# Second mixing product in units of one PSUM bank, with the rounds reordered and the relus split two and two

**Profile.** How to read it: one execution, slowest core, us unless ns; L and a number is a source line. 1 busy time by engine, 2 the same in 40 slices (tenths; PEclk the granted TensorE clock), 3 DMA queues, 4 the chain that set the end, 5 groups by cost and what they waited for, 6 DMA issues and landing times.

```text
span 1063.6 us, 18218 instructions
## 1 busy us (share of the span) xinstructions
PE 866.7 (81%) x7144; PEld 475.3 (45%) x7144; DVE 537.4 (51%) x776; ACT 411.8 (39%) x637; POOL 114.4 (11%) x195
## 2 busy tenths in 40 slices
PE   2788888899899783799999998888788878788843
PEld 1445545655665562363444443344344334344421
DVE  1144523244234352268677656566656566655631
ACT  1244434244345221144344433354344444434421
POOL 3022213022213210000010001100000000000001
PEclk8799979699799766899999999899899899989986
DMA  8796775468735955489334154225364448446464
GB/s 270 275 306 195 216 250 176 156 170 229 251 84 158 277 167 169 169 205 210 112 89 125 50 161 138 73 75 150 91 215 153 131 125 271 138 140 217 111 208 142
DMA packets 112933, 182.12 MB, mean 171 GB/s; under 512 B 21045, under 2 KB 98537, under 8 KB 111050
## 3 DMA queue, kind: packets, MB, share of 16 engines
q1 hardware_dynamic: 92530, 139.09, 44.3%
q0 software_dynamic: 17312, 39.41, 11.5%
q10 hardware_dynamic: 3008, 2.46, 0.9%
HBM read 101.60 MB, written 77.07 MB: 168 GB/s over the span
## 4 chain that ended last, share of the span: by engine, by line
PE 61%; DMA 11%; DVE 10%; ACT 9%; issue 4%; SPq 3%; ACTq 2%; POOL 1%; DVEq 0%
PE psum L993 12%; PE psum L1003 8%; PE psum L1034 8%; PE psum L1113 6%; PE psum L1089 6%; PE psum L1073 6%; PE psum L1046 5%; PE psum L1100 3%; DMA RG<-rows_along_h 3%; DVE RA L1466 3%; ACT RA L1290 3%; PE psum L977 2%; DVE RX L1466 2%; PE psum L982 2%; ACT RA L1284 2%
## 5 line engine op out<-in xcount | busy, mean ns | idle before, releaser
L1276 ACT ACTIVATE RD<-psum 128x384 f32<-128x384 f32 (+3 forms) x122 | 71.4, 585 | 124.8 <-PE psum L1034 43.1
L1034 PE MATMUL psum<-RD,const 64*128 64x384 f32 (+1 forms) x640 | 104.4, 437 | 6.1 <-DVE RD L1418 2.5
L906 POOL DMA_DIRECT2D spectrum<-RA x120 | 71.4, 601 | 306.0 <-DVE RA L1443 211.0
L1418 DVE COPY RD<-psum 128x384 f32<-128x384 f32 (+2 forms) x162 | 67.9, 443 | 67.7 <-PE psum L1034 55.6
L1284 ACT ACTIVATE RA<-psum,RW 112x448 f32<-112x448 f32 (+1 forms) x120 | 64.7, 611 | 90.0 <-PE psum L993 87.3
L1003 PE MATMUL psum<-RA,RW 112*32 112x448 f32 (+1 forms) x960 | 95.0, 529 | 2.1 <-ACT RA L1284 2.1
L1466 DVE SCALAR_TENSOR_TENSOR RA<-psum,RA 128x1344 f32<-128x1344 f32 (+1 forms) x30 | 44.3, 1477 | 90.8 <-ACT RA L1290 90.8
L1034 PEld LDWEIGHTS psum<-RD,const 64*128 64x128 f32 x640 | 62.3, 193 | 49.3 <-issue 27.7
L1276 ACT ACTIVATE RA<-psum 128x384 f32<-128x384 f32 (+2 forms) x72 | 48.1, 702 | 86.1 <-PE psum L982 61.2
L1073 PE MATMUL psum<-RG,RA 96*128 96x448 f32 (+3 forms) x160 | 64.1, 546 | 21.2 <-DMA RA<-fwd_c 21.2
L1046 PE MATMUL psum<-const,RG 128*96 128x66 f32 x512 | 62.6, 302 | 20.9 <-DMA RG<-rows_along_h 14.5
(11 more groups left out here) (109 smaller groups left out, 1177.8 us busy)
## 6 DMA issues: line engine op xcount, KB each, us to landing
RG<-rows_along_h SPq DMA_DIRECT2D x7, 3072.0 KB, 11.2
RX<-x SPq DMA_DIRECT2D x16, 768.0 KB, 7.8
rows_along_h<-RD SPq DMA_DIRECT2D x84, 144.0 KB, 3.0
rows_along_w<-RX SPq DMA_DIRECT2D x54, 192.0 KB, 4.0
rows_along_h<-RD SPq DMA_DIRECT2D x56, 168.0 KB, 2.9
out<-RA POOLq DMA_DIRECT2D x12, 768.0 KB, 6.7
RX<-spectrum SPq DMA_DIRECT2D x24, 336.0 KB
RX<-rows_along_w SPq DMA_DIRECT2D x12, 576.0 KB, 5.2
```

Source lines behind the costliest of these rows:

```text
L906: pool.dma_start(dst, by_chunk(modes_a(s))[rows, j]).then_inc(modes_stored[s % A_SLOTS], 16)
L1034: mm = nc.tensor.matmul(dst, matrices[a][rows], d[rows, ms[0]:ms[-1] + 1, a], start=a == 0, stop=a == 1)
L1276: return nc.scalar.activation(dst, src, ACT.Copy)
L1418: return nc.vector.tensor_copy(dst, src)
```

**Starting point.**

| | before |
|---|---|
| median of three runs | 1062.28 us (1054.16 to 1070.97) |
| the profiled execution | 1065.55 us, its span 1063.6 us |
| busy, PE | 866.7 us (81%), 7144 matmuls |
| busy, DVE | 537.4 us (51%), 776 instructions |
| busy, ACT | 411.8 us (39%), 637 instructions |
| DMA | mean 171 GB/s |

**Reference program.**

```python
def _L0_conv_ref(x, w1, b1, w2, b2):
    xs = jnp.fft.rfft2(xf32, axes=(1, 2))          # 33 x 64 modes of 384 channels
    ...
    o1r = relu(einsum('bxyhi,hio->bxyho', xr, w1[0]) - einsum('bxyhi,hio->bxyho', xi, w1[1]) + b1[0])
    o1i = relu(einsum('bxyhi,hio->bxyho', xi, w1[0]) + einsum('bxyhi,hio->bxyho', xr, w1[1]) + b1[1])
    o2r = einsum('bxyho,hoi->bxyhi', o1r, w2[0]) - einsum('bxyho,hoi->bxyhi', o1i, w2[1]) + b2[0]
    o2i = einsum('bxyho,hoi->bxyhi', o1i, w2[0]) + einsum('bxyho,hoi->bxyhi', o1r, w2[1]) + b2[1]
    ...
    out_c = softshrink(zr, LAMBDA) + 1j * softshrink(zi, LAMBDA)
    out = jnp.fft.irfft2(out_c, s=(H, W), axes=(1, 2))
    return out.astype(dtype) + bias                 # bias is x
```

**Patch.** Each second mixing product (S4, 4L2, 4L3) becomes three units of one bank each; ACT, DVE and the semaphores handle each by itself, and the add follows the third. S2 becomes two units. A wait for PSUM banks is now on the last count, per engine, at which a bank of the unit was last read. ACT takes two relus of a first product and DVE two, where it was three and one. In stage A a quad's S4 is one round later than before, TA and 5A are one round earlier, there is one round less, and S1 of later passes and 6A of passes 0 and 1 are spread over four rounds. In stage C, TC comes before 4L3 and 6C, and the join J is listed in the order by itself, between the two 5C units. The starting rounds of some loads and stores follow.

```diff
-ACT_BLOCKS = 3
+ACT_BLOCKS = 2
-A_ROUNDS, C_ROUNDS = QUADS + 4, QUADS + 3
+A_ROUNDS, C_ROUNDS = QUADS + 3, QUADS + 3
 def first_transform_round(p):
-    return 1 if p == 1 else 6 if p == 2 else 11
+    return 5 * p - 5
 def flip_round(p):
-    return 5 * p + 10
+    return 5 * p + (9 if p < PASSES - 2 else 10)
+def flip_rate(p):
+    return 2 if p < PASSES - 2 else 4
 def order():
     for r in range(A_ROUNDS):
-        S2(r); TA(r-3); 6A: 4 units of a pass; PR; S3(r-1); S1: 4 units; 5A(r-4); S4(r-1); CF(0) in the last two rounds
+        S2M(r); 6A: flip_rate units; S4(r-2, j) for 3 j; S2R(r); S1: 2 units; S3(r-1); PR; 5A(r-3); TA(r-2)
     for r in range(C_ROUNDS):
...
         if 0 <= r - 3 < QUADS:
-            o += [("5C", r - 3, 0), ("5C", r - 3, 1)]
+            o += [("5C", r - 3, 0)]
+        if r + 1 < QUADS:
+            o += [("J", r + 1)]
+        if 0 <= r - 3 < QUADS:
+            o += [("5C", r - 3, 1)]
         if r < QUADS:
-            o += [("4L2", r)]
-        if 0 <= r - 1 < QUADS:
-            o += [("4L3", r - 1)]
+            o += [("4L2", r, j) for j in range(CHUNKS)]
+        if 0 <= r - 2 < QUADS:
+            o += [("TC", r - 2)]
         for p in range(PASSES - 1):
             if 0 <= r - last_inverse_round(p) < S1_UNITS // 2:
                 o += [("6C", p, 2 * (r - last_inverse_round(p)) + v) for v in range(2)]
-        if 0 <= r - 2 < QUADS:
-            o += [("TC", r - 2)]
+        if 0 <= r - 1 < QUADS:
+            o += [("4L3", r - 1, j) for j in range(CHUNKS)]
 class Plan:
...
+    MINIMUM = (("act", ()), ("vec", (0,)))
+    BLOCKS = tuple(("act" if b < ACT_BLOCKS else "vec", (b,)) for b in range(PASS_B))
...
-            self.before[key] = sorted({owner[b] for b in self.banks[key] if b in owner}, key=self.unit.get)
-            for b in self.banks[key]:
-                owner[b] = key
+            self.before[key] = {e: max(last[b][e] for b in banks if e in last[b])
+                                for e in ("act", "vec") if any(e in last[b] for b in banks)}
+            for engine, emptied in copies:
+                done[engine] += 1
+                (self.act if engine == "act" else self.vec)[key] = done[engine]
+                for b in emptied:
+                    last[banks[b]] = {engine: done[engine]}
 @block.tensor
             def take(key):
-                for before in plan.before[key]:
-                    wait_emptied(pe, before)
+                before = plan.before[key]
+                if "vec" in before:
+                    pe.wait_ge(vec_emptied, before["vec"])
+                if "act" in before:
+                    pe.wait_ge(act_emptied, before["act"])
...
-            def mix_second(key, layer, s, slot, first):
+            def mix_second(key, layer, slot, first):
+                _, s, j = key
                 half, n = s // PASS_GROUPS % 2, modes_of(s) * H
-                bank = take(key)
-                wait_emptied(pe, first)
-                for j in range(CHUNKS):
-                    for b in range(PASS_B):
-                        mm = nc.tensor.matmul(bank[b * CHUNK:(b + 1) * CHUNK, j * BANK:j * BANK + n],
-                                              w4[layer][0:ROWS, PASS_B * half + b, j], hidden(slot)[:, b, 0:n],
-                                              start=True, stop=True)
+                to, = take(key)
+                if j == 0:
+                    wait_emptied(pe, first)
+                for b in range(PASS_B):
+                    mm = nc.tensor.matmul(to[b * CHUNK:(b + 1) * CHUNK, 0:n], w4[layer][0:ROWS, PASS_B * half + b, j],
+                                          hidden(slot)[:, b, 0:n], start=True, stop=True)
                 mm.then_inc(filled, 1)
 @block.vector
-            def shrink(key, s, slot):
-                dst, src = o_views(key, s, slot)
+            def shrink(key, slot):
+                dst, src = o_views(key, slot)
                 vec.wait_ge(act_emptied, plan.act[key])
                 nc.vector.scalar_tensor_tensor(out=dst, in0=src, scalar=LAMBDA / 64 if key[0] == "S4" else LAMBDA, in1=dst,
                                                op0=ALU.add, op1=ALU.min).then_inc(vec_emptied, 1)
...
                 elif stage == "4L2":
-                    _, s = key
-                    shrink(key, s, 0)
+                    _, s, j = key
+                    shrink(key, 0)
+                    if j < CHUNKS - 1:
+                        continue
                     vec.wait_ge(vec_emptied, plan.vec[key])
                     add_to(modes_c(s), shrunk(0, s), edges_of(s), 0.5)
```

More of the change, by code:

```diff
@@ L116, in first_transform_round, with flips @@
 def first_transform_round(p):
-    return 1 if p == 1 else 6 if p == 2 else 11
+    return 5 * p - 5
 def flip_round(p):
-    return 5 * p + 10
+    return 5 * p + (9 if p < PASSES - 2 else 10)
+def flip_rate(p):
+    return 2 if p < PASSES - 2 else 4
 def last_inverse_round(p):
     return 5 * p + 9
+def flips(r):
+    found = []
+    for p in range(PASSES - 1):
+        v = flip_rate(p) * (r - flip_round(p))
+        if 0 <= v < PASS_PAIRS * FLIP_UNITS:
+            found += [("6A", p, (v + i) // FLIP_UNITS, (v + i) % FLIP_UNITS) for i in range(flip_rate(p))]
+    return found
 def order():
@@ L131, in order @@
         if r < QUADS:
[L132 to L137, removed]
+            o += [("S2M", r)]
+        o += flips(r)
+        if 0 <= r - 2 < QUADS:
+            o += [("S4", r - 2, j) for j in range(CHUNKS)]
+        if r < QUADS:
+            o += [("S2R", r)]
+        for p in range(1, PASSES):
+            v = 2 * (r - first_transform_round(p))
+            if 0 <= v < S1_UNITS:
+                o += [("S1", p, v), ("S1", p, v + 1)]
+        if 0 <= r - 1 < QUADS:
+            o += [("S3", r - 1)]
         if r == PREP_ROUND:
             o += [("PR",)]
-        if 0 <= r - 1 < QUADS:
[L141 to L151, removed]
+        if 0 <= r - 3 < QUADS:
+            o += [("5A", r - 3, 0), ("5A", r - 3, 1)]
+        if 0 <= r - 2 < QUADS:
+            o += [("TA", r - 2)]
+    o += [("CF", z, h) for z in range(2) for h in range(2)]
     for h in range(2):
@@ L170, in order @@
             o += [("CI", z - 2, 1)]
+            if z == ITEMS - 2:
+                o += [("J", 0)]
         o += [("H2", z, 1)]
@@ L200, in __init__ @@
+    TOGETHER = {"S2M", "S2R", "TA", "TC", "PR", "H1", "H2"}
     def __init__(self):
         self.order = order()
-        self.unit = {key: n for n, key in enumerate(self.order)}
-        self.vec, self.act, v, a = {}, {}, 0, 0
-        self.banks, self.before, owner, at = {}, {}, {}, 0
+        self.unit, self.vec, self.act, self.banks, self.before = {}, {}, {}, {}, {}
+        done, at = {"act": 0, "vec": 0}, 0
+        last = [{} for _ in range(ALL_BANKS)]
         for key in self.order:
[L206 to L213, removed]
+            if key[0] == "J":
+                continue
+            self.unit[key] = len(self.unit)
+            copies = self.EMPTIED[key[0]]
+            n = 1 + max(b for _, banks in copies for b in banks)
+            if at + n > ALL_BANKS and key[0] in self.TOGETHER:
@@ L214, in __init__ @@
                 at = 0
-            self.banks[key] = [(at + i) % ALL_BANKS for i in range(n)]
+            banks = [(at + i) % ALL_BANKS for i in range(n)]
             at = (at + n) % ALL_BANKS
-            self.before[key] = sorted({owner[b] for b in self.banks[key] if b in owner}, key=self.unit.get)
-            for b in self.banks[key]:
-                owner[b] = key
+            self.banks[key] = banks
+            self.before[key] = {e: max(last[b][e] for b in banks if e in last[b])
+                                for e in ("act", "vec") if any(e in last[b] for b in banks)}
@@ L631, in c_updates @@
         def c_updates():
-            counts, k = {("J", 0): QUADS + 1}, QUADS + 1
-            for r in range(QUADS + 1):
-                if r + 1 < QUADS:
+            counts, k = {}, QUADS
+            for key in plan.order:
+                name = {"J": "J", "4L2": "L2", "4L3": "L3"}.get(key[0])
+                if name and key[-1] == (CHUNKS - 1 if name != "J" else key[1]):
                     k += 1
[L636 to L642, removed]
+                    counts[name, key[1]] = k
             return counts
@@ L787, in _ @@
                 for p in range(1, PASSES):
[L788 to L793, removed]
+                    k = r - first_transform_round(p)
+                    if 0 <= k < X_PARTS:
+                        store_stage(p, k, 4)
+                        if p + 1 < PASSES:
+                            load_x(p + 1, k)
+                if 1 <= r and r + 2 < QUADS:
+                    wait_filled(sp, ("S2R", r + 2 - BM_SLOTS))
+                    load_bm(r + 2)
+                if 0 <= r - 3 < QUADS:
                     for part in range(2):
-                        wait_emptied(sp, ("5A", r - 4, part))
-                    store_turned(r - 4)
```

(68 more changed lines are left out.)

130 lines of the change are left out of this document (64 added, 66 removed).

**Estimate beforehand.** PE was taken to bound stages A and C, with gaps that cap the gain. From 1062 us, 34 us of stage C's waits and 12 us in stage A were subtracted, giving 1016 us, range 985 to 1050.

**After the run.** The edit saved 8.8% of the run time.

The changed kernel takes 966.45 us (median of four runs, 962.25 to 968.95) against 1062.12 us before (median of four); the ratio is 0.9118, 95% interval 0.9054 to 0.9182.

A forecast was written before the change was run, and what follows sets the result against it.

The forecast's parts named there:

- PE bounds stage C with gaps: Stages A and C: PE bounds both, with gaps; from 700 to 1000 us it is busy 247.5 us and idle 52.5.
- the gaps come from banks held by the long minimum: Stage C: PE waits for modes not updated or banks still held; waits ending with DVE's minimum are 18.5 and 10.3 us.
- 1.6 us less between a product's end and its banks' release: Stage C, 40 products: one-bank units take about 1.6 us off each tail, which was 2.93 us of relu and minimum.
- some 34 us of stage C's gaps close: Stage C: 28.8 us of waits on the minimum almost whole, plus part of 8.2 us on inverse-transform copies; about 34 us.
- the gaps cap the gain: Stage C: the shortened tails and relus save more than PE's gaps hold, so the gaps limit the gain.
- stage A gives 12 us of closed gaps: Stage A: one round less and flips spread out give 12 us; longest wait kind on ACT 6.6 us, DMA-ended waits stay.
- DVE pays up to 71 us and stays under PE: DVE: 1.2 us more for each of 60 products, 71 us in all, 47 in stage C, yet still under PE.
- The case that it takes over as the limit: DVE becomes what PE's next product waits for; a third or more of 71 us enters the chain, about 1085 us; slower 0.07.

**Why the forecast had the right cause and half the size.**

The main cause of the 96 us is the splitting of each second product into one-bank units. With that part alone undone the kernel took 1025.57 us against 966.45 (ratio to before 0.9656 against 0.9118, about 57 us), and stage C 349.7 us against 305.8. The orders of the rounds come next: by the ratios, stage A's order with its loads and stores is worth 24 us (991.28 us without it), stage C's order 13 us (981.49 us without it). The two-and-two relus (970.39 us with three and one) and the waits bank by bank (970.68 us with waits on whole units) moved nothing that can be measured. The three parts add up to the whole gain, 94 us by the ratio, within the intervals.

**That PE bounds stage C with gaps, and that the gaps come from banks held by the long minimum: right.** The 36.4 us of waits that ended with the minimum between 680 and 1020 us of the kernel before (18.5 and 10.3 us the two largest) shrank to 0.9 us. With the products put back whole, in a round of stage C the banks came free 3.1 us after the product; PE had 1.95 us of other work and stood 1.21 us. Split, they were free after 1.47 us. The forecast of 1.6 us less between a product's end and its banks' release was what the trace shows.

The Trainium skill, Perfetto Trace Analysis, section Optimizing Scalar/DVE Operations, says that where these engines are not saturated but cause bubbles on others, breaking up their instructions may let work finish sooner. The runs agree: DVE was 60% busy in stage C before the change, the split added some 0.31 us of DVE time to each product (3 x 594 ns against 1475), and the time fell.

**That some 34 us of stage C's gaps close: too small.** PE's idle time there fell from 68.5 to 15.7 us, by 52.8. The forecast counted 52.5 us of gaps, in 300 of the stage's 374.6 us, and let the two largest waits on the minimum and a part of those on copies close. In fact 35.5 of 36.4 us of waits on the minimum went, and some 17 us of others, most of them on copies out of PSUM (8.2 and 5.4 us the largest).

**That the gaps cap the gain: wrong, and this is the step that failed.** The sum counted closed gaps alone and so put any change of PE's busy time at nothing. For the same 7144 matmuls it fell from 866.7 to 823.6 us, by 43: 16 us in stage C, 23.5 us in stage A. The granted clock is where most of it shows: its mean rose from 0.95 to 0.98 in stage C and from 0.86 to 0.89 in stage A. The traces record when it stood at which of its two levels, 1.2 and 2.4 GHz; PE was busy 125.8 us at the lower one before and 62.7 us after (its busy time in all stretches with a granted clock of 0.50, added up). The first products of layer 2 had the same shortest and median duration in both kernels (481 and 534 ns), but the longest was 1083 ns before, about twice the median, and 626 ns after. An estimate from these rows: if work at the lower level takes up to twice as long, that level cost at most half of 125.8 and of 62.7 us, and some 31 of the 43 us go with the clock. What the other 12 us or so consist of stays open, as the ends of matmuls are modelled.

What shortened the busy time is shown in part. With stage A's order and the starts of its loads and stores undone it was 844.0 us, 20 us more than in the changed kernel, while PE's idle time in stage A stayed as it was (68.1 against 69.3 us). With the products put back whole it was 831.0 us, only 7 us more, and in the runs that undid neither it lay between 817.8 and 823.6 us. So the split closed gaps, and about half of the fall in busy time hangs on stage A's order; no single run brought back the rest.

The Trainium skill, TensorE: Matmul & The Clock Gate, section A second HAM failure mode: psum-queue depth-cycling, describes a kernel whose PE paused briefly between groups of matmuls as it went round the PSUM banks, so that the clock kept switching between its levels. By that rule closing such gaps gives back more than the gaps. The traces agree in part: in stage C the mean clock rose from 0.95 to 0.98 as 52.8 us of gaps closed, but with the products put back whole it was 0.98 too, with 51.8 us of gaps.

**That stage A gives 12 us of closed gaps: too small by 18, and of the wrong kind.** Stage B's first matmul came 29.9 us earlier. Only 6.5 us of that was PE idle time, since waits on DMA stayed (for that matmul's constants 21.2 us before, 26.0 after); 23.5 us was busy time. The forecast looked at PE's waits on ACT and DVE alone and gave the new order of the rounds little; with that order and its loads and stores undone stage B's first matmul came 14.5 us and stage C's first product 19.7 us later.

**That DVE pays up to 71 us and stays under PE: right in kind, smaller in size.** Its busy time rose by 47.1 us, in stage C by 30.8 us to 84% of the stage, and from 645 us on no wait of PE that ended with it was longer than 1.6 us. The case that it takes over as the limit did not come: with 33 us of its work put back on ACT, by relus three and one, the time did not fall.

**What to carry to other kernels.**

Where PE waits for banks that one long instruction empties, compare two times in the trace: from the product's end to the end of the emptying, and PE's other work until it asks for those banks. If the first is longer, split the emptying by bank or put other work between. Here the split did most; under the new order but with whole products the kernel took 1025.57 us. Once the emptying was shorter than that work, finer waits (970.68 us without them) and other banks (968.44 us with the old ones) brought nothing. Do not take the sum of PE's gaps as the limit of the gain where the granted clock stands below 1: look up how long PE is busy at the lower level (125.8 us here) and count that as a term of its own.

**What was not expected of the hardware.**

ACT spent 10.2 us on issuing four copies between on-chip buffers in one round of stage A, where the first of the four took 0.52 us and the median of all 80 such issues was 0.61 us; PE's transposes stood 5.4 us for a relu that came behind them. Why these three took so long is not shown. From the chain that ended last, changed kernel (start, length):

```profile
325.97 0.52 ACTq L1352
...
326.52 2.35 ACTq L1352
...
328.90 3.58 ACTq L1352
...
332.51 3.66 ACTq L1352
```

Splitting an instruction over three banks costs ACT more than DVE. Three relus of 613 ns took the place of one of 1318 ns, 0.26 us for each further instruction; three minima of 594 ns that of one of 1475 ns, 0.15 us each.
